# Attention block of a diffusion network: turned tiles and projection chunks share three PSUM banks

## What was changed

The chunk's bank and the two banks of turned tiles become one tensor of three banks. The kernel is now written in periods of two tiles; in period J both tiles are turned into banks 2J and 2J + 1 (mod 3) and the chunk goes to bank 2J + 2, so the chunk's bank of one period is the first bank that the next period's tiles are turned into, and its first turned bank is their second. VectorE signals each bank's subtraction by itself: the turn of a period's first tile waits for the first bank of the tile before and for ScalarE's drain of the chunk before, and the chunk waits for the second bank. Reciprocals are turned by VectorE in blocks of 32 x 32 and go to DRAM in four transfers. The values' bias is multiplied by the projection's weights once, in the first batch element, and added to the output's bias, instead of being added to every half. The two small products of the group means and variances move behind the chunk of a period, into a bank of scores. The second key chunk comes ahead of the second query chunk, and queries are swapped between the heads' rows in two parts. At the end the eight output chunks use four banks of scores instead of two banks.

```diff
+PERIODS = 32
 STATS_STEPS = [2, 4, 6, 8, 10, 12, 14, 16]
+MEAN_STEP, VARIANCE_STEP, AFFINE_STEP = 20, 24, 30
+FOLD_STEP = 16
...
-QKV = [("q", 0), ("k", 0), ("q", 1), ("k", 1), ("v", 0), ("v", 1)]
+QKV = [("q", 0), ("k", 0), ("k", 1), ("q", 1), ("v", 0), ("v", 1)]
...
-        recip_dram = nc.dram_tensor("recip_dram", (8, P), F32, kind="Internal").ap()
+        recip_dram = nc.dram_tensor("recip_dram", (2, 8, P), F32, kind="Internal").ap()
...
-        turned = psum("turned", [P, 2, HALF])
+        turned = psum("turned", [P, 3, HALF])
-        dense = psum("dense", [P, HALF])
...
+        def turned_bank(J, bank):
+            return turned[:, (2 * J + bank) % 3, :]
+        def dense_bank(J):
+            return turned[:, (2 * J + 2) % 3, :]
...
+                elif kind == "f":
+                    pe.wait_ge(w_ready, len(W_PARTS) + 1)
+                    pe.wait_ge(v_bias_split, 2)
+                    for o in range(CT):
+                        for c in range(CT):
+                            last = split_product(bank[:, o:o + 1], lambda i: w_proj[:, i, c, o * P:(o + 1) * P],
+                                                 lambda i: v_bias[:, i, c:c + 1], c, CT)
...
-            def turn_rows():
-                nc.tensor.transpose(dense[0:8, 0:P], recip[:, :], ident[:, :]).then_inc(rows_turned, 1)
...
+            def begin_half(b, j, J):
+                if j % 4 == 0:
+                    if begun(J // 4 - 1):
+                        pe.wait_ge(att_scaled, J // 4 - 1)
+                    if j % 8 == 4:
+                        pe.wait_ge(qkv_lo, 24 * b + 6 * (j // 8) + 6)
+            def period(b, j, J, first, final):
+                c, chunk = 2 * j + 2, chunk_at(b, j)
+                scored = not (final and j == PERIODS - 1)
+                pe.wait_ge(probs_ready, 2 * J + 1)
+                if scored:
+                    pair = c // NT
+                    if c % NT == 0:
+                        pe.wait_ge(q_swapped[0], 32 * (CT * b + pair + 1))
+                        pe.wait_ge(k_swapped, 32 * (CT * b + pair + 1))
+                    if c % NT == 8:
+                        pe.wait_ge(q_swapped[1], 32 * (CT * b + pair + 1))
+                    if not final and c - 4 == MEAN_STEP:
+                        pe.wait_ge(gn_done, 20 * b + 33)
+                    if not final and c - 4 == VARIANCE_STEP:
+                        pe.wait_ge(gn_done, 20 * b + 37)
+                    if first and c - 4 == FOLD_STEP:
+                        pe.wait_ge(bias_folded, 1)
+                    score_tile(c)
+                if J == 0:
+                    pe.wait_ge(*drained(-1, BEFORE[-1]))
+                elif chunk_at(b, j - 1):
+                    pe.wait_ge(*drained(b if j else b - 1, chunk_at(b, j - 1)))
+                if J:
+                    pe.wait_ge(pT_lo, 4 * J - 1)
+                turn_tile(J, 0)
+                if J:
+                    pe.wait_ge(pT_lo, 4 * J)
+                if chunk:
+                    dense_chunk(b, chunk, dense_bank(J))
+                elif J >= 4:
+                    begin_half(b, j, J)
+                    attend(J // 4 - 1, 2 * (j % 4), False)
+                if (not final and 2 * j in (MEAN_STEP, VARIANCE_STEP)) or (first and 2 * j == FOLD_STEP):
+                    pe.wait_ge(probs_ready, 2 * J + 3)
+                    if first and 2 * j == FOLD_STEP:
+                        dense_chunk(b, (0, "f", 0, 0), scores[:, 0, 0:HALF])
+                    else:
+                        dense_chunk(b, (0, "g", 0, int(2 * j == VARIANCE_STEP)), scores[:, 0, 0:HALF])
+                pe.wait_ge(probs_ready, 2 * J + 2)
+                if scored:
+                    score_tile(c + 1)
+                pe.wait_ge(pT_lo, 4 * J + 2)
+                turn_tile(J, 1)
+                if J >= 4:
+                    if chunk:
+                        begin_half(b, j, J)
+                        attend(J // 4 - 1, 2 * (j % 4), False)
+                    attend(J // 4 - 1, 2 * (j % 4) + 1, j % 4 == 3)
...
-                                         bias=projb_sb[:, o:o + 1], scale=QKV_SCALE)\
+                                         bias=out_bias[:, o:o + 1], scale=QKV_SCALE)\
...
-            def keep_rows(b, half):
-                act.wait_ge(rows_turned, HB * b + half + 1)
-                nc.scalar.activation(recip_turned[:, :], dense[0:8, 0:P], ACT.Copy).then_inc(rows_kept, 1)
...
-            def turned_lo(b, t, bank):
-                dve.wait_ge(pT_hi, 2 * TB * b + 2 * t + bank + 1)
-                q0 = t % 8 // 2 * P + bank * HD
-                part = [pT[:, t // 8 % 2, i, :, t % 2, q0:q0 + HD] for i in range(2)]
-                split = nc.vector.tensor_tensor(part[1], turned[:, bank, :].rearrange("p (s q) -> p s q", q=HD), part[0],
-                                                ALU.subtract)
-                if bank == 1:
-                    split.then_inc(pT_lo, 1)
+            def turned_lo(J, tile, bank):
+                dve.wait_ge(pT_hi, 4 * J + 2 * tile + bank + 1)
+                half, t = J // 4, J % 4 * 2 + tile
+                q0 = t // 2 * P + bank * HD
+                part = [pT[:, half % 2, i, :, tile, q0:q0 + HD] for i in range(2)]
+                nc.vector.tensor_tensor(part[1], turned_bank(J, bank).rearrange("p (s q) -> p s q", q=HD), part[0],
+                                        ALU.subtract).then_inc(pT_lo, 1)
...
-            def bias_att(b, half):
-                pair = half // 2
-                dve.wait_ge(att_scaled, HB * b + half + 1)
-                nc.vector.tensor_scalar(att32[:, :], att32[:, :], qkvb_sb[:, 2 * CT + pair:2 * CT + pair + 1], None,
-                                        ALU.add).then_inc(att_biased, 1)
...
-            def invert_sums(b, half):
-                dve.wait_ge(probs_ready, TB * b + 8 * half + 8)
-                if begun(count := HB * b + half):
-                    dve.wait_ge(rows_turned, count)
-                nc.vector.reciprocal(recip[:, :], row_sum[:, half % 2, :]).then_inc(recip_ready, 1)
+            def invert_sums(half):
+                dve.wait_ge(probs_ready, 8 * half + 8)
+                if begun(half):
+                    dve.wait_ge(rows_out, 64 * half)
+                else:
+                    dve.wait_ge(recip_clear, 1)
+                nc.vector.reciprocal(recip[:, 0:8], row_sum[:, half % 2, :]).then_inc(recip_ready, 1)
+                dve.wait_ge(recip_ready, half + 1)
+                nc.vector.transpose(recip_turned[:, :], recip[:, :]).then_inc(recip_blocks, 1)
+            def fold_bias(number):
+                dve.wait_ge(dense_done, number)
+                nc.vector.scalar_tensor_tensor(out_bias[:, :], scores[:, 0, 0:CT], QKV_SCALE, projb_sb[:, :],
+                                               ALU.mult, ALU.add).then_inc(bias_folded, 1)
...
+            def rows_to_dram(half):
+                sp.wait_ge(recip_blocks, half + 1)
+                if half >= 2:
+                    sp.wait_ge(rows_in, 32 * (half - 1))
+                for k in range(4):
+                    sp.dma_start(recip_dram[half % 2][:, 32 * k:32 * k + 32], recip_turned[32 * k:32 * k + 8, :])\
+                        .then_inc(rows_out, 16)
+            def rows_from_dram(half):
+                sp.wait_ge(rows_out, 64 * (half + 1))
+                if begun(half):
+                    sp.wait_ge(att_scaled, half)
+                by_head = recip_dram[half % 2].rearrange("(q h) c -> h q c", h=2)
                 for head in range(2):
                     sp.dma_start(recip_rows[head * HD:(head + 1) * HD, :].rearrange("p (q c) -> p q c", c=P),
                                  by_head[head].partition_broadcast(HD)).then_inc(rows_in, 16)
```

More of the change, by code:

```diff
@@ L63, in dense_schedule @@
 def dense_schedule():
-    order = [("q", 1, 0), ("k", 1, 0), ("q", 1, 1), ("p", 0, 0), ("k", 1, 1), ("p", 0, 1), ("p", 0, 2), ("p", 0, 3),
[3 rows of a table removed]
[L70 to L76, removed]
+    order = [("q", 1, 0), ("k", 1, 0), ("k", 1, 1), ("p", 0, 0), ("p", 0, 1), ("p", 0, 2), ("p", 0, 3), ("q", 1, 1),
[3 rows of a table added]
+    return [(n, *chunk) for n, chunk in enumerate(order)]
 def attention_block(nc, x, norm_g, norm_b, qkv_wT, qkv_b, proj_wT, proj_b, out):
@@ L97, in attention_block, with signals_of, chunk_at, dense_count @@
     FIRST_DENSE = len(BEFORE)
[L99 to L110, removed]
+    def signals_of(first, last):
+        kept = [d for d in DENSE if not (first and d[1] == "p") and not (last and d[2] == 4)]
+        if not last:
+            kept += [(MEAN_STEP // 2 + 0.5, "g", 0, 0), (VARIANCE_STEP // 2 + 0.5, "g", 0, 1)]
+        if first:
+            kept.append((FOLD_STEP // 2 + 0.5, "f", 0, 0))
+        return sorted(kept)
+    def chunk_at(b, j):
+        if j < 0:
+            return chunk_at(b - 1, j + PERIODS) if b else None
+        chunk = DENSE[j]
+        if (b == 0 and chunk[1] == "p") or (b == B - 1 and chunk[2] == 4):
+            return None
+        return chunk
```

(259 more changed lines are left out.)

176 lines of the change are left out of this document (61 added, 115 removed), and 6 rows, old and new, of the table order.

## What the kernel has to compute

```python
xg = x.reshape(b, 32, c // 32, s)
xn = ((xg - mean) * rsqrt(var + 1e-5)).reshape(b, c, s) * norm_g + norm_b   # mean, var over group and positions
q, k, v = split(einsum('oc,bcs->bos', qkv_w, xn) + qkv_b, 3)                # each to (b, 8, 64, s)
w = softmax(einsum('bhct,bhcs->bhts', q * scale, k * scale))                # scale = 64 ** -0.25
a = einsum('bhts,bhcs->bhct', w, v).reshape(b, c, s)
out = x + einsum('oc,bcs->bos', proj_w, a) + proj_b
```

## Where the time went without the edit

| | |
|---|---|
| time, median of 3 runs | 3543.1 us (3542.29 to 3543.73) |
| profiled execution, its own time | 3542.22 us |
| its span | 3540.5 us |
| granted TensorE clock, mean | 0.997 |
| TensorE matmul (PE) busy | 3482.4 us, 98% of the span |
| TensorE weight load (PEld) busy | 1951.2 us, 55% |
| VectorE (DVE) busy | 2976.3 us, 84% |
| ScalarE (ACT) busy | 2669.1 us, 75% |
| GpSimd (POOL) busy | 929.2 us, 26% |

### Profiler output for the unedited kernel

One profiled execution on the slowest core, in us unless ns is written; L12 is line 12 of the kernel. 1 busy time (PEld: TensorE's weight loads), 2 busy tenths in 40 slices (PEclk: granted clock), 3 DMA queues, 4 the chain that ended last, 5 costly groups with the idle time before them and its releaser, 6 DMA issues.

```text
span 3540.5 us, 92870 instructions
## 1 busy us (share of the span) xinstructions
PE 3482.4 (98%) x39616; PEld 1951.2 (55%) x39616; DVE 2976.3 (84%) x4423; ACT 2669.1 (75%) x4873; POOL 929.2 (26%) x794
## 2 busy tenths in 40 slices
PE   6999999999999999999999999999999999999998
PEld 3555555555555555555555555555555555555554
DVE  7888888888888888888888888888888888888885
ACT  5777777777777777777877777777777777777775
POOL 3122322323223232222322223232232322323222
PEclk9999999999999999999999999999999999999999
DMA  3122221222212222122221212222122221222112
GB/s 108 40 58 67 64 88 37 73 76 64 88 32 81 67 61 88 43 80 58 68 84 55 73 51 83 67 61 82 40 80 71 69 85 35 70 79 61 52 35 84
DMA packets 185884, 235.12 MB, mean 66 GB/s; under 512 B 18560, under 2 KB 112768, under 8 KB 185472
## 3 DMA queue, kind: packets, MB, share of 16 engines
q1 hardware_dynamic: 185472, 229.20, 21.9%
HBM read 136.33 MB, written 34.08 MB: 48 GB/s over the span
## 4 chain that ended last, share of the span: by engine, by line
PE 96%; DVE 2%; ACT 0%; issue 0%; POOL 0%; DMA 0%; POOLq 0%; SPq 0%; DVEq 0%
PE dense L266 39%; PE scores L330 21%; PE att_acc L340 20%; PE turned L352 15%; DVE pT L606 1%; PE dense L359 1%; DVE neg_max L599 1%; PE scores L266 0%; PE dense L287 0%; ACT pT L494 0%; POOL xn L776 0%; DVE stats L565 0%; DVE w_qkv L726 0%; DMA pT<-x 0%; DMA k_swap<-k_nat 0%
## 5 line engine op out<-in xcount | busy, mean ns | idle before, releaser
L599 DVE TENSOR_REDUCE neg_max<-scores 128x1 f32<-128x1024 f32 x1024 | 1251.6, 1222 | 505.2 <-PE scores L330 495.1
L494 ACT ACTIVATE pT<-turned 128x512 f16<-128x512 f32 x2048 | 1111.4, 594 | 538.5 <-PE turned L352 532.7
L606 DVE TENSOR_TENSOR pT<-turned,pT 128x512 f16<-128x512 f32 x2048 | 1308.3, 680 | 13.8 <-ACT pT L494 9.3
L483 ACT ACTIVATE probs<-scores,neg_max 128x1024 f32<-128x1024 f32 x1024 | 1145.0, 1118 | 11.1 <-DVE neg_max L599 11.0
L330 PE MATMUL scores<-k_nat,q_nat 64*128 64x512 f16 x3072 | 839.5, 380 | 4.3 <-DMA k_swap<-k_nat 2.8
L330 PE MATMUL scores<-k_swap,q_swap 64*128 64x512 f16 x3072 | 839.5, 380 | 0.0
L352 PEld LDWEIGHTS turned<-ident,probs 64*128 64x128 f32 x16384 | 644.9, 139 | 295.1 <-DVE pT L606 165.0
L340 PE MATMUL att_acc<-pT,v_sb 128*64 128x512 f16 x6144 | 764.6, 384 | 0.0
L352 PE MATMUL turned<-ident,probs 64*128 64x64 f32 x16384 | 695.5, 225 | 26.3 <-DVE pT L606 26.3
L266 PE MATMUL dense<-xn,w_qkv 128*128 128x512 f16 x3048 | 703.7, 381 | 1.4
L266 PEld LDWEIGHTS dense<-xn,w_qkv 128*128 128x128 f16 x3048 | 278.4, 98 | 321.0 <-issue 5.9
(11 more groups left out here) (65 smaller groups left out, 1701.3 us busy)
## 6 DMA issues: line engine op xcount, KB each, us to landing
x_in<-x SPq DMA_DIRECT2D x240, 256.0 KB, 3.4
q_swap<-q_nat SPq DMA_DIRECT2D x128, 256.0 KB, 3.7
recip_rows<-recip_dram SPq DMA_DIRECT2D x256, 128.0 KB, 3.0
resid<-x SPq DMA_DIRECT2D x128, 256.0 KB, 3.3
out<-out_sb SPq DMA_DIRECT2D x128, 256.0 KB, 2.4
k_swap<-k_nat SPq DMA_DIRECT2D x128, 128.0 KB, 2.4
att<-att_spare SPq DMA_DIRECT2D x32, 256.0 KB, 3.1
pT<-qkv_wT SPq DMA_DIRECT2D x3, 768.0 KB, 8.5
```

The source lines that it names most:

```text
L483: nc.scalar.activation(probs[:, t % 2, :], scores[:, t % 2, :], ACT.Exp, bias=neg_max[:, t % 4:t % 4 + 1], accum_out=row_sum[:, t // 8 % 2 ...
L494: nc.scalar.activation(pT[:, t // 8 % 2, 0, :, t % 2, q0:q0 + HD], turned[:, bank, :].rearrange("p (s q) -> p s q", q=HD), ACT.Copy).then_ ...
L599: nc.vector.tensor_reduce(neg_max[:, t % 4:t % 4 + 1], scores[:, t % 2, :], AX.X, ALU.max, negate=True).then_inc(max_ready, 1)
L606: split = nc.vector.tensor_tensor(part[1], turned[:, bank, :].rearrange("p (s q) -> p s q", q=HD), part[0], ALU.subtract)
```

## Measured

The edit saved 2.2% of the run time.

| | before | after |
|---|---|---|
| time, median | 3543.41 us (3542.29 to 3545.31) | 3466.47 us (3464.56 to 3467.18) |
| ratio | | 0.978 (95%: 0.9765 to 0.980) |
| span of the profiled execution | 3540.5 us | 3464.0 us |
| granted TensorE clock | 0.997 | 0.998 |
| TensorE matmul busy | 3482.4 us, 98% | 3413.0 us, 99% |

What follows compares the result with a forecast made beforehand. The prediction took TensorE to bound the kernel in the steady state, through 512 equal cycles of two query tiles. Its terms, 26 + 31 + 8 - 5 = 60 us saved, gave 3483 us, range 3468 to 3512.

Steps and rivals of the forecast that it cites:

- The reciprocals' turn: On TensorE's chain, the fp32 turn of the reciprocals goes: 0.20 us once per half, 128 times, so 26 us.
- the ordinary even turn: Even tile's turn no longer waits for VectorE to leave both odd-tile banks: 0.08 us in 384 cycles, 31 us.
- The stalls of the first and last element: In the first and last batch turns stall 26.3 us in all; an estimated third goes, 8 us.
- VectorE's lost work: Work that VectorE loses through the change lies off TensorE's path; no gain was counted for it.
- The bias product: Adds 48 weight loads of 98 ns once to TensorE's path, costing about 5 us.
- The way to slower: Next even turn waits for ScalarE's drain, chunk for VectorE; 0.2 us every cycle costs 102 us, 3585 us; slower 0.05.

## Afterwards

### Why the prediction was right in its mechanism and too small by 17 us

**Main cause.** TensorE set the time, and most of the gain is the rotation of three banks, which lets the turn of an even tile (the 16 transposes of its probabilities) start when VectorE has left one bank of the odd tile instead of two. With the rotation undone (fixed banks, both subtractions awaited) and all else of the change in place the kernel took 3517.6 us instead of 3466.5 us, so 51 of the 77 us hang on it.

Some 38 us of that are ordinary cycles of two tiles, 6.682 us with fixed banks and 6.607 us with the rotation, 512 times; 5.6 us are waits listed in the first and last batch element (24.3 against 18.7 us), 3 us three cycles an element with group statistics, and 5 us the cycle at tile 40, which the rest of the change makes late (7.11 us with fixed banks, 6.77 us in the kernel before).

The other 27 us (3544.7 - 3517.6) come without the rotation. Two runs on the kernel before account for about that: the reciprocals turned by VectorE instead of TensorE gave 20 us, the aggregation of group statistics moved behind the subtractions gave 9 us; the 5 us at tile 40 go the other way. The rotation was not put alone into the kernel before, and the new order of the chunks, the queries' swap in two parts and the banks of the last chunks were not run alone.

**The reciprocals' turn and the ordinary even turn: right.** The forecast took 26 us for the reciprocals' turn and 31 us for 0.08 us in three even turns out of four, 57 us. In the two traces four cycles took 6.682 + 6.871 + 6.627 + 6.682 = 26.86 us before and 4 x 6.607 = 26.43 us after; 0.434 us x 128 = 56 us. The split between the two depends on the order, since the reciprocals' turn hid the wait of the even turn behind it: moved alone it gave 20 us, and without it all four even turns show the wait. That is why undoing the rotation costs 38 us in ordinary cycles and not 31 us.

**The stalls of the first and last element: right, partly by luck.** The forecast guessed that a third of 26.3 us of listed waits would go, 8 us. They fell to 18.7 us, by 7.6 us. Nothing measured before spoke for a third, and TensorE's granted clock at the start was not the same in the two executions (0.93 and 0.97 over the first 100 us).

**The step that failed: the order of VectorE's list was left out of the sum.** The forecast counted VectorE's lost work as off TensorE's path, which nearly held, and had no term for where the work that stays stands in VectorE's list. In the kernel before, the aggregation of the group statistics (199 ns, four times an element) stood ahead of the two subtractions that release the banks, and the even turn behind it took 0.71 us instead of 0.57 us. Moved alone behind them it gave 9.4 us (3535.3 against 3544.7 us), the largest part of the missing 17 us. With fixed banks in the changed kernel these cycles are ordinary too (6.68 us), so the order is enough for this part.

**The bias product: 5 us forecast, 1.2 us.** The 48 small products took one piece of 1.18 us on the chain. The forecast multiplied the 98 ns that the rows give for one weight load by 48, and so was 3.8 us too high.

**A second term left out: the two group products.** They are cheaper behind a chunk: their four-cycle group took 27.34 us before against 26.86 us for ordinary ones (0.48 us more) and 26.66 against 26.43 us after (0.23 us more), some 4 us in 15 elements. With fixed banks it is 27.11 against 26.73 us (0.38 us more), so 1.5 us of the 4 us come without the rotation. That is read from the traces; no run moves the products alone.

Together: 56 us for the ordinary cycles and the reciprocals' turn, 7.6 us of listed waits, 9.4 us for the aggregation and 4 us for the group products, less 1.2 us for the bias product, are 76 of the 77 us. The readings come from different runs, so that they close this well is not proof of each.

**VectorE's saved work: almost off the path.** With the bias added to every half again, 475 ns x 128 = 61 us of VectorE's time, the kernel took 3472.1 us, 5.6 us more; 4.8 us of that lie in the one cycle of an element, at tile 40, where VectorE comes late in its new order. Ordinary cycles stayed at 6.607 us, so relief of VectorE paid in one place and is not what removed the wait of the even turns.

**The way to slower did not come.** The forecast named one way to a longer time: the chunk's bank being the next even turn's bank, that turn could have had to wait for ScalarE's drain of the chunk. The even turn takes 0.49 us in every ordinary cycle, as the odd one does, and TensorE's listed waits in the kernel after name no drain of a chunk.

**The end gave little.** Four banks for the last eight output chunks did not shorten what follows the attention sums: from there to the end 3464.0 - 3437.5 = 26.5 us, before 3540.5 - 3515.1 = 25.5 us. Before, the chain ran on TensorE's output products there until 3535.9 us; after, it leaves TensorE for the stores and the residual's load:

```profile
...
3437.47 5.30 PE scores L295 x24
...
3444.91 3.99 DMA out<-out_sb
...
3451.50 3.95 DMA resid<-x
...
```

### What to carry to other kernels

When a saturated engine waits 0.08 us in each of 512 cycles, the table of waits does not show it; here it listed 31 waits, 26.3 us in all, none of them in an ordinary cycle, and the matmul was busy 98%. It shows as one piece of the chain that takes 0.57 us where its twin takes 0.49 us, and as the weight loads' idle time (165 us, then 26 us). The Trainium skill, page "Perfetto Trace Analysis", section "Identifying the Most-Contended Engine", says that the busy share of matmuls is not a good measure of distance from the roofline; this trace agrees, for the change took 2.2% off a time in which the matmul was busy 98%.

To remove such a wait, release each buffer by itself and rotate it with one that is idle in that part of the cycle; size the gain by the cycles where the releasing engine has most to do as well as by the ordinary one (with fixed banks the cycle at tile 40 lost 0.41 us, an ordinary one 0.075 us). In the releasing engine's list, what releases goes ahead of what doesn't: 199 ns on the wrong side of the subtractions cost 9 us.

### What the runs showed of the hardware

A weight load's duration in the rows is not what it costs in a stream. The instructions of the bias product, all at one stretch, have a median of 96 ns for a load of 128 x 128 fp16 and 163 ns for a matmul of one column, and 48 of each began within 1.2 us and took one piece of 1.18 us on the chain:

```profile
...
L295 PEld LDWEIGHTS scores<-v_bias,w_proj x48: 95/96/98, 97.9 to 99.1; 128*128 128x128 f16 x48
L295 PE MATMUL scores<-v_bias,w_proj x48: 163/163/167, 97.9 to 99.1; 128*128 128x1 f16 x48
...
```

```profile
...
98.09 1.18 PE scores L295 x48
...
```

1.18 us / 48 = 25 ns a pair.

Where VectorE's normalising and GpSimd's split of a chunk overlapped, the one that began second took longer. VectorE's normalising took 1.24 us instead of 0.54 us in 15 of its 120 places in the kernel after, all in the cycle at tile 40; in the kernel before it took 0.54 us in that cycle. In VectorE's new order the reciprocals stand there between its own part of the split and the normalising, and GpSimd's part begins 0.20 us ahead of the normalising. In 45 other places VectorE began 0.16 us ahead; there the normalising took 0.54 us and GpSimd's part 1.39 us instead of 1.16 us. One place where VectorE began first and the one at tile 40 (VectorE's and GpSimd's timelines, in turn):

```profile
...
1655.35 0.54 DVE L699 TENSOR_SCALAR x_in<-x_in,xn_scale,xn_shift 128x512 f32<-128x512 f32 x1
...
```

```profile
...
1655.51 1.39 POOL L817 TENSOR_TENSOR k_nat<-qkv,k_nat 128x512 f16<-128x512 f32 x1 [5.21 <-DVE k_nat L691]
...
```

```profile
...
1662.58 1.24 DVE L699 TENSOR_SCALAR x_in<-x_in,xn_scale,xn_shift 128x512 f32<-128x512 f32 x1
...
```

```profile
...
1662.38 1.16 POOL L817 TENSOR_TENSOR q_nat<-qkv,q_nat 128x512 f16<-128x512 f32 x1 [5.47 <-DVE q_nat L691]
...
```

The Trainium skill, page "SBUF — State Buffer", section "SBUF: two separate sides", says that VectorE in some modes and GpSimd share a pair of ports that one instruction holds to its end while the other waits. The trace agrees in that the one that began second took longer, 60 of 60 times, and VectorE's instruction at tile 40 ends 0.28 us behind GpSimd's; no run here separates this from other causes. The 0.70 us that VectorE loses there are more than the 0.41 us by which the cycle at tile 40 is longer with fixed banks than with the rotation; that they are its cause is not shown by a run.
